# Masked gates of the next item behind this item's decay products, and no key-state product in the first chunk of a prefix item

**Profiler page.** How to read it: one execution, slowest core, us unless ns; L and a number is a source line. 1 busy time by engine, 2 the same in 40 slices (tenths; PEclk the granted TensorE clock), 3 DMA queues, 4 the chain that set the end, 5 groups by cost and what they waited for, 6 DMA issues and landing times.

```text
span 1183.2 us, 34649 instructions; the slowest of 8 cores (1170.8 to 1183.2 us)
## 1 busy us (share of the span) xinstructions
PE 1043.9 (88%) x11438; PEld 729.8 (62%) x11438; DVE 857.5 (72%) x2559; ACT 793.8 (67%) x2297; POOL 567.7 (48%) x1129
## 2 busy tenths in 40 slices
PE   5566999999999999999999999999999999888587
PEld 4333666666666666666666666666666666666335
DVE  3476878887888888887878787888788888642232
ACT  1454777787877787878777787878787878444210
POOL 3243336456464646564746464646546464422200
PEclk9777999999999999999999999999999999787779
DMA  4012121212112121211111212121211211130000
GB/s 137 1 28 51 33 52 31 47 33 50 35 33 50 34 50 34 49 33 37 26 48 34 50 34 50 31 51 30 50 34 33 51 34 33 16 128 24 1 1 18
DMA packets 144832, 47.19 MB, mean 40 GB/s; under 512 B 137328, under 2 KB 137584, under 8 KB 144272
## 3 DMA queue, kind: packets, MB, share of 16 engines
q1 hardware_dynamic: 144512, 44.46, 16.4%
q10 hardware_dynamic: 144, 0.52, 0.1%
HBM read 38.01 MB, written 6.95 MB: 38 GB/s over the span
## 4 chain that ended last, share of the span: by engine, by line
PE 51%; POOL 21%; ACT 9%; issue 8%; DVE 7%; DMA 2%; POOLq 1%; ACTq 0%; DVEq 0%; SPq 0%
PE pb L1241 12%; POOL gm L434 5%; PE pb L1249 5%; ACT squares L632 4%; PE x_ L1410 3%; PE j_ L1387 3%; POOL gt L515 3%; PE v_ L1307 3%; PE x_ L1422 3%; POOL rs L456 3%; PE x_ L1398 3%; PE pb L1270 2%; DVE lt L941 2%; PE y L1322 2%; PE q_ L1404 2%
## 5 line engine op out<-in xcount | busy, mean ns | idle before, releaser
L907 DVE SCALAR_TENSOR_TENSOR cv_th<-raw,conv_par,cv_th 128x512 f32<-128x512 f32 x336 | 255.7, 762 | 29.8 <-ACT cv_th L609 16.9
L1241 PE MATMUL pb<-ht,wa 128*128 128x512 f32 (+1 forms) x512 | 228.6, 571 | 6.2 <-ACT vs L656 6.2
L434 POOL TENSOR_SCALAR gm<-mask_incl,table 128x128 f32<-128x128 f32 x256 | 169.4, 681 | 0.0
L1241 PEld LDWEIGHTS pb<-ht,wa 128*128 128x128 f32 x512 | 91.0, 198 | 72.3 <-issue 70.0
L1012 DVE SCALAR_TENSOR_TENSOR states<-states,table,x_ 128x128 f32<-128x128 f32 x256 | 76.5, 338 | 80.4 <-PE x_ L1422 80.0
L968 DVE TENSOR_TENSOR solve_tmp<-blocks,tinv 64x15 f32<-64x15 f32 (+7 forms) x480 | 99.7, 208 | 25.0 <-POOL tinv L495 16.4
L608 ACT ACTIVATE raw<-pb 128x512 f32<-128x512 f32 x112 | 66.6, 595 | 72.5 <-PE pb L1241 71.8
L1003 DVE SCALAR_TENSOR_TENSOR rn<-x_,table,vs 128x128 f32<-128x128 f32 x256 | 79.7, 342 | 46.1 <-PE x_ L1398 46.0
L715 ACT ACTIVATE us_end<-x_,sca 128x128 f32<-128x128 f32 x256 | 80.0, 364 | 40.3 <-PE x_ L1410 38.8
L1422 PE MATMUL x_<-us_end,ktok 128*128 128x256 f32 x256 | 88.0, 426 | 20.4 <-ACT us L721 19.6
L515 POOL TENSOR_TENSOR gt<-ob,sg 128x256 f32<-128x256 f32 x64 | 63.1, 986 | 88.6 <-PE v_ L1317 86.6
(11 more groups left out here) (187 smaller groups left out, 2293.8 us busy)
## 6 DMA issues: line engine op xcount, KB each, us to landing
wa<-w_qkv SPq DMA_DIRECT2D x32, 512.0 KB, 4.2
wc<-w_c SPq DMA_DIRECT2D x16, 512.0 KB, 3.7
l_scratch<-lt SPq DMA_DIRECT2D x128, 32.0 KB, 1.6
t16t<-t_scratch SPq DMA_DIRECT2D x32, 128.0 KB, 2.4
blocks<-l_scratch SPq DMA_DIRECT2D x64, 32.0 KB, 2.1
t_scratch<-tinv SPq DMA_DIRECT2D x64, 32.0 KB, 1.9
cv_th<-w_gu SPq DMA_DIRECT2D x1, 2048.0 KB, 11.0
pt<-x SPq DMA_DIRECT2D x3, 512.0 KB, 12.0
```

What stands on the lines that cost most here:

```text
L434: pool.tensor_scalar(gm[:, unit(h, c), :], mask_incl[:, :], scalar_of(a, G_, c, h), 1.0, ALU.mult, ALU.mult).then_inc(S["gm_ready"], 1)
L907: dve.scalar_tensor_tensor(out=cv[:, i, :], in0=raw[:, i, TAIL - j:TAIL - j + TOK], scalar=conv_par[:, a.k, i, j:j + 1], in1=cv[:, i, :], ...
L1241: last = mm(PB[i % 2][:, 0:tokens.stop - tokens.start], wa[a.p][:, k, i * P:(i + 1) * P], ht[a.half][:, k, tokens], start=(k == 0), stop=( ...
```

**Timings so far.**

| what | value |
|---|---|
| time, median of 3 runs | 1186.54 us (1183.2 to 1186.65) |
| the profiled execution: its time, its span on the slowest core | 1184.73 us, 1183.2 us |
| spans of the 8 cores | 1170.8 to 1183.2 us |
| granted clock of the cores | 0.952 to 0.959 |
| TensorE busy | 1043.9 us, 88% |
| VectorE busy | 857.5 us, 72% |
| ScalarE busy | 793.8 us, 67% |
| GpSimd busy | 567.7 us, 48% |

**Task.**

```python
h = _layernorm(x) * (1 + ca) + sa
q, k, v = split(silu(causal_conv1d(h @ W_qkv)))      # k and q are then l2-normalised
g = -exp(A_log) * softplus(a + dt_bias);  beta = sigmoid(b)
def step(state, inp):                                 # state0 = 0
    state = state * exp(g_t)
    kv_pred = einsum('bhk,bhkv->bhv', k_t, state)
    delta = b_t * (v_t - kv_pred)
    state = state + einsum('bhk,bhv->bhkv', k_t, delta)
    return state, einsum('bhk,bhkv->bhv', q_t, state)
x = x + ga * (rms(core) * norm_gamma * sigmoid(z)) @ W_out
x = x + gb * ffn(_layernorm(x) * (1 + cb) + sb)
```

**Change tried.** GpSimd no longer computes `masked_g(a)` in front of the slot's other work. It computes the gates of item a+1 while a is in its first stage: where a is a prefix item ahead of `key_scalars(a)`, where a is full behind `query_scalars(a)`, so ahead of the next slot's `step(o, 3)` and `head`. Each half of the tiles waits for the decay product that read it last. Item 0's gates come before the first slot. In the first chunk of a prefix item the state is zero: the key-state product and `rn` are left out, `w_rows` reads `vs` itself, and the state is written as the negated product in one VectorE operation; the memset of the states goes. The remaining edits count semaphores accordingly.

```diff
--- before.py
+++ after.py
@@ -56,8 +56,13 @@
 RING = 4
 VEC = (0, 1, 3, 4)
 ITEMS = HALVES * KH
-POOL_SETUP = 14
+POOL_SETUP = 13
 WC = KD * 2 * P + 2 * D
+
+
+def carried_steps(items):
+
+    return NC * items - (items - items // HALVES)
 
 
 class Item(NamedTuple):
@@ -110,6 +115,14 @@
     def before(self, of_prefix, of_full):
 
         return of_prefix * (self.n - self.f) + of_full * self.f
+
+    def carried(self, j):
+
+        return self.full or j > 0
+
+    def carried_step(self, j):
+
+        return carried_steps(self.n) + j + (1 if self.full else 0)
 
     def part(self, i):
 
@@ -396,8 +409,7 @@
                                      base=0, pattern=[[1, SB], [-1, SB]], channel_multiplier=0))
             for m in minv:
                 setup(pool.memset(m[:, :, :], 0.0))
-            setup(pool.memset(t64, 0.0))
-            setup(pool.memset(states[:, :, :], 0.0), True)
+            setup(pool.memset(t64, 0.0), True)
             assert issued[0] == POOL_SETUP
 
             def deviations(step, lo, hi):
@@ -428,8 +440,8 @@
             def masked_g(a):
 
                 need(pool, S["ht_psum"], 2 * KD)
-                need(pool, S["d_done"], a.n * 2)
                 for h in range(2):
+                    need(pool, S["d_done"], (a.n - 1) * 2 + h + 1)
                     for c in range(NC):
                         pool.tensor_scalar(gm[:, unit(h, c), :], mask_incl[:, :], scalar_of(a, G_, c, h), 1.0,
                                            ALU.mult, ALU.mult).then_inc(S["gm_ready"], 1)
@@ -534,8 +546,6 @@
                 if full(c):
                     step(c, 0)
                     gates(c, 1)
-                if a is not None:
-                    masked_g(a)
                 if s is not None:
                     start_solver(s)
                 if c is not None and not c.full:
@@ -544,15 +554,20 @@
                     save_tail(a)
                 if full(c):
                     step(c, 1)
+                if a is not None and not a.full and a.n + 1 < ITEMS:
+                    masked_g(Item(a.n + 1))
                 if a is not None:
                     key_scalars(a)
                 if full(c):
                     step(c, 2)
                 if full(a):
                     query_scalars(a)
+                if full(a) and a.n + 1 < ITEMS:
+                    masked_g(Item(a.n + 1))
                 if full(d):
                     gates(d, 0)
 
+            masked_g(Item(0))
             slots(slot)
             deviations(HALVES, NCC, NCC + NC)
 
@@ -650,7 +665,7 @@
             def v_rows(s, h):
 
                 n, r = s.n, s.r
-                need(act, S["r_ready"], (n - 3) * NU)
+                need(act, S["r_ready"], 2 * carried_steps(n - 3))
                 act.wait_ge(S["sc_ready"], n * 2 + 2)
                 for c in range(NC):
                     act.activation(vs[r][:, unit(h, c), :], PB[h][:, c * P:(c + 1) * P], ACT.Copy,
@@ -916,7 +931,7 @@
                 if i == 0:
                     need(dve, S["qs_done"], (s.f - 1) * NC)
                 elif i == 1:
-                    need(dve, S["ks_done"], (n - 3) * NC)
+                    need(dve, S["ks_done"], carried_steps(n - 3))
                 else:
                     need(dve, S["v_tr"], n * 2)
                 dst = (qt[s.r][:, :], kt[s.r][:, :], vt[:, 0, :], vt[:, 1, :])[i]
@@ -997,16 +1012,23 @@
 
             def right_side(c, j, h):
 
+                if not c.carried(j):
+                    return
                 if h == 0:
                     dve.wait_ge(S["vs_ready"], c.n * NU + NU)
                     need(dve, S["w_done"], c.n * NC + j)
                 dve.scalar_tensor_tensor(out=rn[:, h, :], in0=X[:, h * P:(h + 1) * P],
                                          scalar=scalar_of(c, EXP_G, j, h), in1=vs[c.r][:, unit(h, j), :],
-                                         op0=ALU.mult, op1=ALU.subtract)._wait_ge(S["ks_done"], c.n * NC + j + 1
+                                         op0=ALU.mult, op1=ALU.subtract)._wait_ge(S["ks_done"], c.carried_step(j)
                                                                                   ).then_inc(S["r_ready"], 1)
 
             def state(c, j):
 
+                if not c.carried(j):
+
+                    dve.wait_ge(S["su_done"], c.n * NC + j + 1)
+                    dve.tensor_scalar(states[:, c.k, :], X[:, 0:2 * P], -1.0, None, ALU.mult).then_inc(S["s_upd"], 2)
+                    return
                 for h in range(2):
                     st = states[:, c.k, h * P:(h + 1) * P]
                     dve.scalar_tensor_tensor(out=st, in0=st, scalar=scalar_of(c, EXP_ALL, j, h),
@@ -1245,7 +1267,7 @@
 
             def decay(a, h):
 
-                pe.wait_ge(S["gm_ready"], a.n * NU + NU)
+                pe.wait_ge(S["gm_ready"], a.n * NU + (h + 1) * NC)
                 mm(PB[h][:, :], mask_after[:, :], gm[:, h * NC:(h + 1) * NC, :].rearrange("p c i -> p (c i)"),
                    start=True, stop=True)._wait_ge(S["conv_start"], a.part(2 + h)).then_inc(S["d_done"], 1)
 
@@ -1395,6 +1417,9 @@
                     if c.full:
                         pe.wait_ge(S["s_masked"], c.k + 1)
                     pe.wait_ge(S["minv_ready"], n + 1)
+                if not c.carried(j):
+                    need(pe, S["s_upd"], n * NU)
+                    return
                 ks = mm(X[:, 0:2 * P], kt[c.r][:, cs], states[:, c.k, :], start=True, stop=True)
                 if n * NU + 2 * j > 0:
                     ks._wait_ge(S["s_upd"], n * NU + 2 * j)
@@ -1406,9 +1431,14 @@
             def w_rows(c, j):
 
                 n = c.n
+                if c.carried(j):
+                    ready = S["r_ready"], 2 * c.carried_step(j)
+                else:
+                    ready = S["vs_ready"], n * NU + NU
                 for h in range(2):
-                    last = mm(X[:, (2 + h) * P:(3 + h) * P], minv[c.p][:, unit(h, j), :], rn[:, h, :], start=True, stop=True
-                              )._wait_ge(S["r_ready"], n * NU + 2 * j + 2)
+                    right = rn[:, h, :] if c.carried(j) else vs[c.r][:, unit(h, j), :]
+                    last = mm(X[:, (2 + h) * P:(3 + h) * P], minv[c.p][:, unit(h, j), :], right, start=True, stop=True
+                              )._wait_ge(*ready)
                 last.then_inc(S["w_done"], 1)
 
             def chunk_out(c, j):
```

**After the run.** Run time went up by 3.8%.

| | before | after |
|---|---|---|
| time, median | 1186.26 us | 1230.12 us (1228.42 to 1233.77) |
| ratio | | 1.038, 95% interval 1.0351 to 1.0409 |
| span of the slowest core, profiled | 1183.2 us | 1228.7 us |
| granted clock of the cores | 0.952 to 0.959 | 0.931 to 0.935 |

The account below looks back on a forecast made before the run. The kernel was taken as a loop of engines handing over, TensorE nearly always busy in fixed order, fed by VectorE, which waits for GpSimd's first write into `raw`. Sum: 1186.5 + 51 - 5 = 1232 us, range 1205 to 1252.

Parts of the forecast that it names:

- The order argument: GpSimd, VectorE, TensorE in 13 prefix slots: gates enter ahead of `step(o, 3)`, memset, VectorE's tap and a TensorE product without slack.
- its 3.9 us of a pair: Net delay in each pair of items with a prefix slot, 13 slots (6 to 30): about 3.9 us, together 51 us.
- The gates: GpSimd's eight masked gates, moved between query scalars and `step(o, 3)`: put 5.66 us in front of VectorE's next work.
- The last step: `step(o, 3)` on GpSimd: 4.3 us beside a busy VectorE, about 1.5 us less with VectorE halted, as the 2.8 us one.
- The stretch ahead: GpSimd's query scalars, until about 515.3 us, ahead of `step(o, 3)`: the sum held no change for them.
- TensorE's clock: The prediction had no term for TensorE's speed after waiting; it only took off 0.2 us of TensorE's wait for gates.
- Which engine carries the delay: VectorE, already waiting 0.89 us for the memset of `raw`, was to wait longer and so feed TensorE late.
- The small gain: Dropped product saves TensorE about 0.43 us, mostly swallowed by a 0.91 us wait for ScalarE; 0.3 us in 16 pairs, 5 us.
- The full items' gates: They move into a GpSimd gap and were not waited for; no time was put in the sum for them.
- The way to the other side: Taps and `step(o, 3)` have slack, halted engines catch up, 0.43 us and more a pair shows: about 1178 us; faster 0.05.

**Why the time rose by 44 us, and what the prediction had right and wrong.**

**The main cause.** GpSimd computes the eight masked gates of the next prefix item ahead of two things that other engines wait for with no slack: the last output step of a full item (`step(o, 3)`, for TensorE) and the memset of the first columns of `raw` (for VectorE, whose right sides TensorE needs next). With only these gates put back behind the memset the kernel took 0.993 (0.988 to 0.998) of the time before, with them in the new place 1.038 (on another chip). In steady pairs of slots that is 61.8 against 66.6 us: 2.8 us by which the memset comes later, and 1.5 to 2.3 us by which TensorE's products run slower after it has waited.

**The order argument was right.** The prediction said that the gates enter a chain from the query scalars over the last step and the memset to VectorE's first tap and a product of TensorE, in 13 slots. The trace after shows VectorE waiting for the memset in 13 slots, 46.4 us in all (3.86 us in a steady slot, 0.89 before), and the time of 1230 us came out beside the 1232 forecast. But the sum left out one term and misjudged others, and that its 3.9 us of a pair came out near what was measured (4.0 us in the mean of twelve pairs, 4.8 in steady ones) is in part luck:

- *The gates, said to put in 5.66 us.* They put in 2.85 us. The 5.66 us were read where VectorE was busy (5.30 of those 5.67 us); in the new place VectorE was busy 0.96 of 2.85 us. A duration was carried from one surrounding to another.
- *The last step, said to give back 1.5 us because VectorE is halted.* The duration came out, 2.8 us forecast and 2.7 measured, but not for this reason. With only the prefix items' gates put back, so with no halt by them, the step also took 2.7 us, and with nothing but the key-state product dropped 3.0 us. The step of 2.8 us from which the forecast was taken ran beside a VectorE busy 2.71 of 2.78 us.
- *The stretch ahead, held to be unchanged.* From the last key scalars to the end of the query scalars GpSimd took 5.5 us before (509.82 to 515.29 us) and 7.6 us after (525.46 to 533.09 us), 2.2 us more. So the memset came 3.3 us later against the key scalars (9.8 to 13.1 us): +2.8 of gates, -1.6 of the step, +2.2 of this stretch. The last two belong to the dropped product and not to the gates: with the product dropped and the prefix items' gates back, the stretch took 7.6 us and the step 2.7 us, the memset came 10.3 us behind the key scalars, and no time was lost. So the gates cost their 2.8 us, and nothing of it came back.
- *TensorE's clock, not in the sum.* This is the step that failed. The prediction priced the delay alone and put nothing for what it does to TensorE's speed. TensorE idled 2.4 us in a steady slot of this kind, in 12 of the 13 slots the granted clock then fell from 1.00 to 0.50, and the products behind took 1.0 us more (2.91 against 1.88 for a projection, 3.62 in other pairs) and 0.5 us more (1.22 against 0.71 for the `w_rows`). That is 1.5 to 2.3 us in a pair, a third to near half of the loss. The terms now close: 61.8 + 2.8 + 1.5 = 66.1 us, where pairs with a projection of 2.91 us took 66.05, and 61.8 + 2.8 + 2.3 = 66.9 us, where those with one of 3.62 us took 67.07. With 1.98 us of otherwise useless products put into the wait a pair went down from 66.6 to 65.0 us, and the kernel from a ratio of 1.038 to 1.024. By the Trainium skill, page "TensorE: Matmul & The Clock Gate", part 1, the array's clock is gated to half by how busy it has been recently; the traces agree (0.50 behind the idle stretch, 1.00 where it was filled), though in one slot of 13 the clock stayed at 1.00 behind the same waits, and no run shows what set that one apart.
- *Which engine carries the delay.* The prediction put it on VectorE's wait for the memset. That wait is sufficient but not needed: with the memset ahead of the gates, and only the step late, the ratio was 1.042; with only the memset late 1.041. Both end in TensorE's list ahead of the same product, so mending one left all of the loss.

**The small gain was sized well.** The dropped key-state product was given 5 us, and most of its own time was said to be swallowed by the wait for ScalarE's query squares. Alone it gave a ratio of 0.9956 (0.9931 to 0.998), some 5 us. That wait grew by 7.3 us where 6.9 us of products went, so by these sums the product's own time was swallowed whole and the gain has another source, which no run isolates: here too the number is better than the term. Together with the full items' gates in their gap, 0.9933. The full items' gates had not been waited for before, and moving them cost nothing: with them moved and the prefix items' in place, no loss is seen.

**The way to the other side**, a kernel faster than before at about 1178 us, had the taps and the last step with slack to spare. They had none: TensorE waited 1.27 us for the step and 1.12 us behind the tap.

The page "SBUF — State Buffer" of the Trainium skill, section "SBUF: two separate sides", says that VectorE, in operations with two SBUF inputs, and GpSimd share one pair of ports, and that whichever starts first holds it for its whole instruction while the other waits. The durations of the gates agree: the eight gates took 5.66 us beside a busy VectorE, 2.85 us beside a mostly idle one, and 3.34 us where VectorE was let go on. VectorE's busy time alone doesn't tell it, as the output step of 2.8 us beside a busy VectorE shows.

**What to carry to other kernels.**

An engine's gap is only free if what stands behind it in that engine's list has slack as well: look for who waits for the next two or three entries, not only for the one that is moved. When two late results feed the same ordered list of TensorE, mending one wins nothing; change both or move the work behind both. Where TensorE is near always busy, price a new wait with the slower products behind it: here 2.4 us of idle time made the products behind it 1.5 to 2.3 us longer, in 12 of 13 slots. And when two edits go in together, run each alone before giving one of them a change in durations: here the shorter step and the longer stretch ahead of it looked like effects of the moved gates and came with the dropped product.

**What was not expected of the hardware.**

- Work whose result is thrown away made the kernel faster than the kernel after, by 1.4% of the time before (1.024 against 1.038, on different chips; 65.0 against 66.6 us a pair).
- A GpSimd tile of 128x128 took 0.36 us (2.85 / 8) or 0.71 us (5.66 / 8), the first beside a VectorE busy 0.96 of 2.85 us, the second beside one busy 5.30 of 5.67 us.
